# POOL takes the layernorm and the halving of c in the first eight steps, and the splits are reordered

## The edit

- The layernorm (x - mean) * rstd moves from DVE to POOL, with a negated mean so that it is an addition and a multiplication; DVE makes the negated mean in each statistics round. Its batches are spread evenly: 0 to 3 at the start, then two in each of steps 1 to 6.
- The scaling and halving of c moves from two ACT passes to two POOL passes (scale in place, copy to float16); POOL's subtraction stays.
- DVE's remainder of the first weight group comes ahead of the reduction of the other groups' maxima, and PE forms the first query product ahead of the second maxima. The remaining splits go to two places of each step ('a' and 'b').
- The order within `fill` and `early` changes on POOL, ACT, DVE and PE, and the load of x's second part goes ahead of that of c.

```diff
--- before.py
+++ after.py
@@ -60,7 +60,7 @@
 SQ_AT = {0: (0, 1), 1: (1, 3)}
 STAT_AT = {0: (1, 2), 1: (2, 4)}
 ROOT_AT = {1: (1, 2), 2: (2, 4)}
-APPLY_AT = {0: (2, 4), 1: (4, 8), 3: (8, 12), 4: (12, 14), 5: (14, 16)}
+APPLY_AT = {1: (4, 6), 2: (6, 8), 3: (8, 10), 4: (10, 12), 5: (12, 14), 6: (14, 16)}
 LN_AT = {'first': (0, 1), 1: (1, 2), 2: (2, 3), 3: (3, 4), 4: (4, 5), 5: (5, 6), 6: (6, 8)}
 C_AT = {1: (0, 1), 2: (1, 2), 3: (2, 3), 4: (3, 4)}
 ABS_AT = {5: 0, 6: 1, 7: 2}
@@ -114,6 +114,7 @@
         gqk = sb("gqk", [P, 2])
         mv = sb("mv", [P, B, 2])
         rstd = sb("rstd", [P, B])
+        nmean = sb("nmean", [P, B])
         negh = sb("negh", [P, 16])
         amax = sb("amax", [P, 4])
         wmax = sb("wmax", [P, G])
@@ -201,6 +202,7 @@
         w_hi = sem("w_hi")
         w_lo = sem("w_lo")
         asum_ok = sem("asum_ok")
+        c_sc = sem("c_sc")
         c_hi = sem("c_hi")
         c_lo = sem("c_lo")
         scl_ok = sem("scl_ok")
@@ -410,8 +412,9 @@
         for g in range(1, G):
             splits.append((c_cols(g), cT_f[:, group_cols(g)], 1))
 
-        HI_AT = {'start': (0, 3), 0: (3, 9), 1: (9, 10), 2: (10, 12)}
-        LO_AT = {'start': (0, 1, 2), 0: (3, 4, 5, 6), 1: (7,), 2: (8,), 5: (9,), 6: (10, 11)}
+        HI_AT = {'start': (0, 3), (0, 'a'): (3, 5), (0, 'b'): (5, 9), (1, 'b'): (9, 10), (2, 'b'): (10, 12)}
+        LO_AT = {'first': (0,), 'cT': (1,), 'wk': (2,), (0, 'b'): (3, 4), (1, 'a'): (5,), (1, 'b'): (6,), (2, 'a'): (7,),
+                 (2, 'b'): (8,), (5, 'a'): (9,), (6, 'a'): (10, 11)}
         W_SPLIT, CT_SPLIT = 9, 12
 
 
@@ -432,8 +435,8 @@
                 sp.dma_start(wq_f[:, g, :, :], wqP[:, g, :, :]).then_inc(wq_in[g], 16)
             sp.dma_start(wvT_f, wvP).then_inc(wvo_in[1], 16)
             sp.dma_start(wo_f, woP).then_inc(wvo_in[0], 16)
+            x_load(1)
             sp.dma_start(c_f, ctxP).then_inc(c_in, 16)
-            x_load(1)
             x_load(2)
             x_load(3)
 
@@ -498,11 +501,27 @@
                 c = slice(XB * lo, XB * hi)
                 pool.tensor_tensor(rstd[:, c], rstd[:, c], negh[:, c], ALU.pow).then_inc(rstd_ok, 1)
 
+            def layernorm(lo, hi):
+
+                for b in range(lo, hi):
+                    pool.wait_ge(rstd_ok, min(b // XB, 2) + 1)
+                    if b >= XB:
+                        pool.wait_ge(hT_ps, b // 2 - 1)
+                    pool.tensor_scalar(hf_of(b), xs[:, b, :], nmean[:, b:b + 1], rstd[:, b:b + 1],
+                                       ALU.add, ALU.mult).then_inc(h_ok, 1)
+
             roots(0, 1)
-
-            def c_low(i):
+            layernorm(0, 4)
+
+            def c_split(i):
 
                 c = slice(XB * i, XB * i + XB)
+                if i == 0:
+                    pool.wait_ge(c_in, 16)
+                    pool.wait_ge(scl_ok, 1)
+                pool.tensor_scalar(c_f[:, c, :], c_f[:, c, :], scl[:, 1:2], 1.0, ALU.mult, ALU.mult).then_inc(c_sc, 1)
+                pool.wait_ge(c_sc, i + 1)
+                pool.tensor_copy(cs[:, 0, c, :], c_f[:, c, :]).then_inc(c_hi, 1)
                 pool.wait_ge(c_hi, i + 1)
                 pool.tensor_tensor(cs[:, 1, c, :], c_f[:, c, :], cs[:, 0, c, :], ALU.subtract).then_inc(c_lo, 1)
 
@@ -551,9 +570,13 @@
                     pool.tensor_tensor(rkq[:, g % 4, :], kqe[:, g % 2, :], negh[:, 0:2 * HG],
                                        ALU.pow).then_inc(root_ok, 1)
 
-            def c_lows(b, g):
+            def c_splits(b, g):
                 for i in range(*C_AT.get(now(b, g), (0, 0))):
-                    c_low(i)
+                    c_split(i)
+
+            def layernorms(b, g):
+                if now(b, g) in APPLY_AT:
+                    layernorm(*APPLY_AT[now(b, g)])
 
             def p_low(b, g):
                 if live(b, g, AT_X):
@@ -564,20 +587,20 @@
                                        ALU.subtract).then_inc(plo_ok, 1)
 
             def fill(b, g):
+                q_square_low(b, g)
                 roots_at(b, g)
-                q_square_low(b, g)
+                kq_roots(b, g)
+                layernorms(b, g)
                 A_root(b, g)
-                c_lows(b, g)
-                kq_roots(b, g)
+                c_splits(b, g)
 
             def early(b, g):
                 q_square_low(b, g)
-                roots_at(b, g)
+                layernorms(b, g)
                 p_scaled(b, g)
-                A_root(b, g)
                 p_low(b, g)
                 kq_roots(b, g)
-                c_lows(b, g)
+                c_splits(b, g)
 
             def step(b, g):
                 q_square_low(b, g)
@@ -664,13 +687,6 @@
             split("start")
             absolutes(2, wk_in[1], wk_f[:, GW:INNER], amax2[:, 1:2])
 
-            def c_high(i):
-
-                c = slice(XB * i, XB * i + XB)
-                act.wait_ge(c_in, 16)
-                copy_scaled(cs[:, 0, c, :], c_f[:, c, :], scl[:, 1:2])
-                copy_scaled(c_f[:, c, :], c_f[:, c, :], scl[:, 1:2]).then_inc(c_hi, 1)
-
             def A_out(at):
 
                 for i in range(*A_AT.get(at, (0, 0))):
@@ -695,10 +711,6 @@
 
             def A_squares_at(b, g):
                 A_squares(now(b, g))
-
-            def c_highs(b, g):
-                for i in range(*C_AT.get(now(b, g), (0, 0))):
-                    c_high(i)
 
             def ffn_round(b, g):
                 if not isinstance(b, int) and g == 0:
@@ -719,8 +731,8 @@
                                              bias=nbias[:, s, h:h + 1], accum_out=psm[:, s, h:h + 1])
                     ins.then_inc(exp_ok, 1)
 
-            def splits_at(b, g):
-                split(now(b, g))
+            def splits_at(b, g, part):
+                split((now(b, g), part))
 
             def ffn_absolutes(b, g):
                 if now(b, g) in ABS_AT:
@@ -766,13 +778,15 @@
                     act.activation(ohl[:, s, 0, :], OB, ACT.Copy, scale=O_SHIFT).then_inc(ohi_ok, 1)
 
             def fill(b, g):
-                A_squares_at(b, g)
+                if now(b, g) == 0:
+                    A_squares_at(b, g)
                 ln_highs(b, g)
-                splits_at(b, g)
                 q_pieces(b, g)
-                c_highs(b, g)
-                ffn_absolutes(b, g)
+                splits_at(b, g, 'a')
                 k_squares(b, g)
+                if now(b, g) > 0:
+                    A_squares_at(b, g)
+                splits_at(b, g, 'b')
                 A_outs(b, g)
 
             def early(b, g):
@@ -871,17 +883,9 @@
                 for b in range(c.start, c.stop):
                     ins = dve.bn_aggr(mv[:, b, :], st6[:, b, :])
                 link(ins)
+                dve.tensor_scalar(nmean[:, c], mv[:, c, 0], -1.0, None, ALU.mult)
                 dve.tensor_scalar(rstd[:, c], mv[:, c, 1], LN_EPS, H_SCALE ** -2, ALU.add,
                                   ALU.mult).then_inc(stats, 1)
-
-            def layernorm(lo, hi):
-
-                for b in range(lo, hi):
-                    dve.wait_ge(rstd_ok, min(b // XB, 2) + 1)
-                    if b >= XB:
-                        dve.wait_ge(hT_ps, b // 2 - 1)
-                    dve.tensor_scalar(hf_of(b), xs[:, b, :], mv[:, b, 0:1], rstd[:, b:b + 1],
-                                      ALU.subtract, ALU.mult).then_inc(h_ok, 1)
 
             def amax_of(n, src):
                 return dve.tensor_reduce(amax[:, n:n + 1], src, axis=AX_X, op=ALU.max, apply_absolute_value=True)
@@ -918,7 +922,6 @@
             amax_of(3, gg[:, :])
             dve.wait_ge(wq_in[0], 16)
             amax_of(0, wq_f[:, 0, :, :].rearrange("p k n -> p (k n)")).then_inc(amax_ok, 1)
-            layernorm(0, 2)
             dve.wait_ge(gT_ps, 1)
             maxima(4, MB[0:4, P:2 * P])
             dve.wait_ge(gmax_ps, 1)
@@ -942,13 +945,15 @@
                     dve.scalar_tensor_tensor(out=dst(1), in0=src, scalar=scl[:, n:n + 1], in1=dst(0),
                                              op0=ALU.mult, op1=ALU.subtract).then_inc(w_lo, 1)
 
+            split("first")
             weight_max(1)
             weight_max(2)
             link(weight_max(3))
             dve.tensor_reduce(amax2[:, 0:1], wmax[:, 1:G], axis=AX_X, op=ALU.max).then_inc(amax2_ok, 1)
-            split("start")
+            split("cT")
             dve.wait_ge(gT_ps, 2)
             maxima(2, MB[0:2, P:2 * P])
+            split("wk")
             dve.wait_ge(gmax_ps, 2)
             link(dve.tensor_scalar(tmp2[:, 0:2], MB[:, 8:10], TINY, None, ALU.max))
             link(dve.reciprocal(tmp2[:, 2:4], tmp2[:, 0:2]))
@@ -1003,10 +1008,6 @@
                                           ALU.mult).then_inc(pss_ok, 1)
                     else:
                         dve.tensor_tensor(pss[:, s, :], psm[:, s, :], c_psum[:, 0, :], ALU.mult).then_inc(pss_ok, 1)
-
-            def layernorms(b, g):
-                if now(b, g) in APPLY_AT:
-                    layernorm(*APPLY_AT[now(b, g)])
 
             def q_norm(b, g):
```

(24 more changed lines are left out.)

## The program it belongs to

```python
q = (layernorm(x) @ Wq).reshape(B, Sq, H, D)
k = (ctx @ Wk).reshape(B, Skv, H, D)
v = (ctx @ Wv).reshape(B, Skv, H, D)
q = rmsnorm(q, gq); k = rmsnorm(k, gk)
attn = softmax(einsum('bqhd,bkhd->bhqk', q, k) / sqrt(D))
x = x + einsum('bhqk,bkhd->bqhd', attn, v).reshape(B, Sq, H * D) @ Wo
# FFN on layernorm(x): qa = activation_quant (8 bit), qw = weight_quant (-1, 0, 1)
h = silu(qa(x) @ qw(w_gate).T) * (qa(x) @ qw(w_up).T)
x = x + qa(rms_norm(h, ln_weight)) @ qw(w_down).T
```

## Baseline

| | |
|---|---|
| time, median of 3 runs | 470.94 us |
| span of the profiled execution | 469.0 us |
| busy PE / DVE / ACT / POOL | 405.0 / 429.8 / 432.5 / 390.4 us |
| the same as a share of the span | 86% / 92% / 92% / 83% |
| chain that ended last, by engine | ACT 43%, POOL 18%, issue 18%, DVE 14%, PE 4%, DMA 2% |

### Its profile

One profiled execution on the slowest core, in us unless ns is written; L12 is line 12 of the kernel. 1 busy time (PEld: TensorE's weight loads), 2 busy tenths in 40 slices (PEclk: granted clock), 3 DMA queues, 4 the chain that ended last, 5 costly groups with the idle time before them and its releaser, 6 DMA issues.

```text
span 469.0 us, 14552 instructions
## 1 busy us (share of the span) xinstructions
PE 405.0 (86%) x4462; PEld 309.3 (66%) x4462; DVE 429.8 (92%) x1247; ACT 432.5 (92%) x1460; POOL 390.4 (83%) x362
## 2 busy tenths in 40 slices
PE   0257876899999999999999999999899779788885
PEld 0245755677787777777777787777787555546553
DVE  3899899899999999999999999999798868999995
ACT  3598999999999999999999999999999679999983
POOL 2037576799999999999999999999999966888882
PEclk9976999999999999999999999999999899999999
DMA  8941924256454454454454454454446542000011
GB/s 292 430 173 24 309 50 93 53 121 143 98 122 94 95 120 98 99 117 97 94 119 100 96 121 96 93 120 103 104 92 119 115 68 25 11 24 34 22 36 57
DMA packets 140238, 50.18 MB, mean 107 GB/s; under 512 B 135856, under 2 KB 137904, under 8 KB 139312
## 3 DMA queue, kind: packets, MB, share of 16 engines
q1 hardware_dynamic: 139920, 48.78, 42.3%
q10 hardware_dynamic: 288, 1.05, 0.6%
HBM read 14.16 MB, written 2.10 MB: 35 GB/s over the span
## 4 chain that ended last, share of the span: by engine, by line
ACT 43%; POOL 18%; issue 18%; DVE 14%; PE 4%; DMA 2%; ACTq 0%; POOLq 0%; SPq 0%; DVEq 0%
ACT work L717 14%; ACT kjunk L755 8%; ACT qhl L636 6%; ACT qshl L739 5%; POOL rkq L551 4%; ACT ohl L766 4%; POOL phl L563 3%; ACT work L741 3%; POOL work L541 2%; POOL stage L605 2%; POOL qshl L528 2%; DVE ham L1242 2%; DMA stage<-in_wqP 2%; POOL hrr L611 1%; DVE wqs L942 1%
## 5 line engine op out<-in xcount | busy, mean ns | idle before, releaser
L717 ACT ACTIVATE work<-SO,nbias,rkq 128x128 f32<-128x128 f32 x256 | 115.6, 484 | 2.0 <-DVE nbias L1093 2.0
L551 POOL TENSOR_TENSOR rkq<-kqe,negh 128x8 f32<-128x8 f32 x65 | 109.7, 1688 | 6.8 <-DVE kqe L1080 6.6
L379 PE MATMUL KQ<-hT,wqs 128*128 (+1 forms) x1536 | 100.9, 223 | 4.0 <-DVE qhl L1070 3.8
L379 PEld LDWEIGHTS KQ<-hT,wqs 128*128 128x128 f16 x1536 | 93.1, 100 | 10.7 <-issue 6.0
L528 POOL TENSOR_TENSOR qshl<-work,qshl 128x512 f16<-128x512 f32 x64 | 74.0, 1156 | 27.0 <-ACT work L741 26.9
L379 PE MATMUL EB<-As,ohl 128*128 128x256 f16 x768 | 95.6, 275 | 0.2 <-issue 0.2
L379 PEld LDWEIGHTS EB<-As,ohl 128*128 128x128 f16 x768 | 75.7, 99 | 22.9 <-issue 0.7
L563 POOL TENSOR_TENSOR phl<-work,phl 128x512 f16<-128x512 f32 x64 | 74.1, 1157 | 7.7 <-DVE phl L1154 5.9
L541 POOL TENSOR_TENSOR work<-work,rinv 128x512 f32<-128x512 f32 x64 | 66.5, 1039 | 7.3 <-DVE rinv L1038 7.2
L379 PEld LDWEIGHTS SO<-kT,qhl 128*128 128x128 f16 x768 | 43.9, 98 | 27.5 <-DMA kT<-khl 18.8
L379 PE MATMUL SO<-kT,qhl 128*128 128x128 f16 x768 | 53.7, 219 | 8.2 <-DMA kT<-khl 4.2
(11 more groups left out here) (162 smaller groups left out, 918.8 us busy)
## 6 DMA issues: line engine op xcount, KB each, us to landing
xs<-in_xP SPq DMA_DIRECT2D x4, 512.0 KB, 20.9
stage<-in_wqP SPq DMA_DIRECT2D x4, 512.0 KB, 10.6
wvo<-in_woP SPq DMA_DIRECT2D x1, 2048.0 KB, 17.8
out<-wqs SPq DMA_DIRECT2D x16, 128.0 KB, 1.7
raw<-in_ctxT ACTq DMA_DIRECT2D x1, 1024.0 KB, 6.5
wvo<-in_wvP SPq DMA_DIRECT2D x1, 1024.0 KB, 13.5
raw<-in_ctxP SPq DMA_DIRECT2D x1, 1024.0 KB, 19.8
kT<-khl SPq DMA_TRANSPOSE x64, 2.8
```

What stands on the lines that cost most here:

```text
L379: last = matmul(out, lhsT=left(i), rhs=right(j), start=start and n == 0, stop=stop and n == 2)
L551: pool.tensor_tensor(rkq[:, g % 4, :], kqe[:, g % 2, :], negh[:, 0:2 * HG], ALU.pow).then_inc(root_ok, 1)
L717: ins = act.activation(pe[:, s, c], SB[:, c], ACT.Exp, scale=rkq[:, (g - AT_X + 1) % 4, HG + h:HG + h + 1], bias=nbias[:, s, h:h + 1], acc ...
```

## Measured

Change in run time: +0.73%.

The changed kernel takes 473.28 us (median of 5 runs, 472.30 to 476.80) against 470.39 us before (median of 5 runs in the same session): a ratio of 1.0073, 95% interval 1.0037 to 1.0108. It is slower by 0.7%. The profiled execution has a span of 470.5 us, against 469.0 us.

The account below looks back on a forecast made before the run. DVE, then ACT, were taken to bound the first eight steps: DVE gives about 4, c 1 to 2, the start 1 to 2, less about 2 for queueing and PE: 5 to 6 us less, 465.5 us (461.5 to 470).

Parts of the forecast that it names:

- What is won or lost at the entrance stays to the end: Loop behind the first eight of 64 head-group steps keeps its code, so a gain or loss there stays in total.
- The first query product can start near 17 us, and ACT fills its wait: At the start: with the first weight group split ahead, near 17 us instead of 22.61; counted as 1 to 2 us.
- DVE gives 4 us and ACT 1 to 2 us, because their passes lie on the chain: First eight steps: 16 layernorm applications off DVE give about 4 us, eight c passes off ACT 1 to 2.
- POOL has room: at most 16 us more against 18.9 us free from 30 to 90 us, with 2 us for queueing and PE's products: After 30 us POOL's free time holds the added passes; queueing and PE's float32 products for A take back about 2 us.
- The strongest way to the other side: POOL's passes at the two-input rate or above, 474 us: Steps 2 to 5 become POOL-bound, roots behind the added passes come late, 474 us; chance 0.07 for slower.

## Review

### Why the prediction was wrong

The prediction was 465.5 us (461.5 to 470), 5 to 6 us faster than before; measured were 473.28 us, 2.9 us slower. A step below is the time from one of POOL's inverse roots for k and q to the next, which it forms once a step; they start at 55.19, 62.50, 69.89 and 77.15 us for steps 3 to 6 before, at 52.09, 62.24, 71.33 and 80.10 us after.

The main cause: POOL's added passes lengthened steps 3 to 5 by 6.05 us (28.0 us instead of 22.0), more than the 3.1 us won ahead of them. In steps 3 and 4 POOL's list became longer than the step; in step 5 PE waited for POOL's layernorm pair and worked at a low clock. Two things show it. With every instruction in its place and only POOL's added passes narrowed to 8 columns, the kernel took 469.3 us, 4.0 us less than the changed one and a ratio of 0.9967 (0.9945 to 0.9990) to the kernel before; steps 3, 4 and 5 shrank by 1.63, 1.23 and 0.41 us, what POOL's list lost in each (1.63, 1.22 and 0.42). And all four kernels that had both moves in full, in whatever order the other engines worked, had steps 3 to 5 of 10.1 or 10.2, 9.1 and 8.8 us (7.3, 7.4 and 7.3 us before), whereas none with a move undone had this series.

This is about half of the miss. The narrowed kernel wins back 4.0 of the 7.8 us between forecast and measurement; its step 1 is as long as in the changed kernel (11.5 us instead of 7.95), so the 3.6 us of lead that were lost there are no matter of the length of POOL's added passes. And the moves are not the only burden: with both undone and the rest of the change kept the kernel took 474.3 us, no better than with them.

Point by point:

- **What is won or lost at the entrance stays to the end.** Right to about 1 us: from step 8 on the steps are 4.8 us in both kernels; the lag is 2.56 us at step 8 and 1.5 us at the end of the profiled executions (470.5 and 469.0 us).
- **The first query product can start near 17 us, and ACT fills its wait.** Right: it started at 17.29 us instead of 22.61, ACT's wait for the second scales fell from 3.4 to 1.9 us, and the first roots came 4.2 us earlier. I had counted 1 to 2 us for it; 3.1 us of lead were left at the roots of step 3, with the relief of DVE and ACT in them.
- **DVE gives 4 us and ACT 1 to 2 us, because their passes lie on the chain.** The passes went, but the time didn't: from 30 to 60 us DVE was busy 24.8 us instead of 28.1 and ACT 23.4 instead of 27.9, and both waited instead. The layernorm stayed on the chain, as POOL's work: 8.5% of it from 9 to 60 us, after 8.7% as DVE's.
- **POOL has room: at most 16 us more against 18.9 us free from 30 to 90 us, with 2 us for queueing and PE's products.** This is the step that failed: the 2 us came out as 6.05. The size of the addition wasn't off: after 30 us it was 12 x 0.554 + 4 x 0.688 + 4 x 0.856 = 12.8 us. The comparison was made over 60 us, but a step is what has to hold it. Step 3 lasted 7.31 us with POOL busy 5.08, so 2.2 us were free; the changed POOL did 9.64 us of work between the same two roots: two layernorm pairs (2.18 us), the scaling and copy of c (1.30 us) and the subtraction of c, which the new order put between them (1.16 us). The bounds of the prediction would have shown it: as an estimate, two pairs and two passes over c are 4 x 0.6 + 2 x 1.15 = 4.7 us against the 2.2 us free. POOL's new order also puts this ahead of the softmax product, and DVE's copy waited 3.4 us for it, with the biases, the exponentials and A's remainder behind. No run had the passes whole in another order on POOL, so what the order alone costs is open.
- **The strongest way to the other side: POOL's passes at the two-input rate or above, 474 us.** The mechanism and nearly the time came true, without its condition: the layernorm pass took 0.55 us (bound 0.6), scaling and copy 0.69 and mostly 0.61 us (bound 1.15; one copy took 1.60). POOL became the bound in steps 3 and 4 although its passes were faster than that. A chance of 0.07 was too little for a case that needed only a count by step.
- **Not in the sum at all: PE's clock.** PE had nothing to do for 3.69 us, until 0.4 us after POOL's remainder of the softmax, and from 72 to 81 us the granted clock was 0.52 where it had been 1.00; 24 query products took 2.35 us instead of 1.51. From 75.45 to 81.27 us PE was on the chain with work that took 5.8 us; the same groups before had run from 72.75 to 76.34 us, 3.6 us. Of these 2.2 us, 1.1 fall on the way to the roots of step 6 and the rest behind them. No run held the clock up with POOL still slow, so this share is read from the traces and not measured by itself. PE was busy 7.0 of the 8 us from 72 to 80 us at a clock of 0.50, and from 80 to 84 us the clock was 0.91. The trace agrees with the Trainium skill, "TensorE: Matmul & The Clock Gate", section "What's actually happening", by which the low clock is the default and activity releases it.

The terms themselves add up to 4 to 6 us, not 5 to 6, and the bound on POOL's addition to 16.4 us, not 16; neither changes the outcome.

What became of the lead lost in step 1 is less settled. It was 6.35 us at the roots of step 1 and 2.76 us at those of step 2, with PE waiting 6.3 us for ACT's squares of Wv and Wo. With the squares first again the kernel was no faster (474.9 us), and PE waited 3.3 us for the squares and 5.4 us for DVE's clamp of their total; with the clamp ahead too it took 475.9 us, and PE waited 6.2 us for DVE's remainder of h. Three orders, three places for the wait and no gain. This fits a lead that was work put off (squares, two rounds of statistics) and not work saved, but no run shows that by itself, and which order would be best stays open. With only the moves and POOL's new order this step also grew, from 7.95 to 10.4 us.

The parts don't add up either. The moves with POOL's new order alone cost 9.7 us (479.7 against 470.0 us), the rest of the change alone 4.3 us (474.3), both together 2.9 us. The reordering needs the room that the moves give on DVE: without them DVE was busy 9.96 of 10 us from 55 to 65 us and step 3 took 10.4 us, as long as with them. Against that kernel the changed one is 2.2 us shorter in step 1 and 2.7 us longer in steps 3 to 5. Taking back the layernorm alone gave 471.4 us, ratio 1.0028 (1.0000 to 1.0056), and the passes over c alone 473.1 us, not to be told from 473.28.

### What to carry to other kernels

When work moves to an engine with free time in a software pipeline, count its list for each step, with the new passes at the places where they will stand, and compare it with the length of the step; a sum over many steps hides the one that overflows. Ask what stands behind the new passes in the same list: in a list that is full, a pass put ahead of one that others wait for costs its full length, as here 1.63 us for 1.63 us. A lead early in a fill is not yet a gain: of the 6.35 us here 3.6 were gone one step later.

### What the runs showed of the hardware

One-input passes on POOL cost less per column than two-input ones, but have a fixed part: at 8 columns the layernorm pass still takes 347 ns. Float32 in SBUF, 128 partitions:

| POOL pass | ns |
|---|---|
| subtract two tensors, 512 columns, to float16 | 1155 |
| scale, 512 columns | 688 (32 columns: 288) |
| copy to float16, 512 columns | 610 in three of four, 1600 once (32 columns: 209) |
| add and multiply by per-partition scalars, 256 columns | 554 (8 columns: 347) |

The layernorm pass takes 404 ns on DVE, its median in the trace before. The Trainium skill, "GPSIMD Engine Reference", section "Elementwise — side-by-side cycle accounting", gives about 2.6 cycles an element for two inputs and 1.8 at best for a tight loop, at 1.2 GHz: as an estimate 1109 and 768 ns for 512 columns. The two-input pass agrees within 5%; the one-input passes of 512 columns, 688 and mostly 610 ns, were faster than 768, and the measurement decides.
